# One tile shape, 64 rows by 32 columns, for all products of the attention heads

### What does this kernel compute?

```python
def attn(x, Wq, Wk, Wv, Wo):            # B, T, d = 2, 2048, 256; h = 16 heads, dh = 16
    v = _log_map(mu, x)
    q = proj_h(v @ Wq.T)                # (B, h, T, dh)
    k = proj_h(v @ Wk.T)
    vv = jnp.transpose((v @ Wv.T).reshape(B, T, h, dh), (0, 2, 1, 3))
    sc = (-jnp.einsum('bhqi,bhki->bhqk', q[..., :1], k[..., :1])
          + jnp.einsum('bhqc,bhkc->bhqk', q[..., 1:], k[..., 1:])) / dh ** 0.5
    at = jax.nn.softmax(sc, axis=-1)
    out = jnp.einsum('bhqk,bhkc->bhqc', at, vv)
    out = jnp.transpose(out, (0, 2, 1, 3)).reshape(B, T, d)
    return _project(_exp_map(mu, out @ Wo.T))

x = x + _layernorm(attn(_layernorm(x), Wq, Wk, Wv, Wo))
x = x + _layernorm(ffn(_layernorm(x), W_r, W_k, W_v, mu_r, mu_k))
```

### Which lines change?

All products of the heads take tiles of 64 rows by 32 columns. A score product and a group product of 128 columns become four of 32 columns. The value product of 128 rows becomes two of 64 rows; the upper half of the keys adds up in bank 6, the lower in bank 7, so a head takes both banks. VectorE transposes both, adds the 17 used columns of each group, and goes on as before. The value products of a head's block 0, which stood at the end of block 1, now stand in block 2, ahead of the scores of block 3, and those of block 1 follow them in the same block.

```diff
@@ -138,6 +139,7 @@
         shift_row = sb("shift_row", [KB, P], F16)
         o_head = square[:, 0:2, :]
         o_turned = square[:, 2, :]
+        o_other = square[:, 3, :]
         o_tokens = o_turned.rearrange("p (j i) -> p j i", i=VW)
         rden = sb("rden", [P, KB])
 
@@ -173,8 +175,8 @@
         s_half, s_gsum, s_vhead, s_gps, s_gmax, s_shT, s_shrow = map(
             sem, ("s_half", "s_gsum", "s_vhead", "s_gps", "s_gmax", "s_shT", "s_shrow"))
         s_shift = [sem(f"s_shift{n}") for n in range(2)]
-        s_scores, s_exp, s_pv, s_turned, s_rden, s_divided, s_out = map(
-            sem, ("s_scores", "s_exp", "s_pv", "s_turned", "s_rden", "s_divided", "s_out"))
+        s_scores, s_exp, s_pv, s_summed, s_turned, s_rden, s_divided, s_out = map(
+            sem, ("s_scores", "s_exp", "s_pv", "s_summed", "s_turned", "s_rden", "s_divided", "s_out"))
         s_dims = [sem(f"s_dims{n}") for n in range(2)]
 
         e_wo, e_woc, e_ss = map(sem, ("e_wo", "e_woc", "e_ss"))
@@ -887,8 +889,13 @@
             def divide(g, m):
 
                 dve.wait_ge(s_pv, g * KB + KB)
-                nc.vector.transpose(o_turned, ps[:, 6 + m % 2, :]).then_inc(s_turned, 1)
+                nc.vector.transpose(o_turned, ps[:, 6, :])
+                nc.vector.transpose(o_other, ps[:, 7, :]).then_inc(s_turned, 1)
                 dve.wait_ge(s_turned, g + 1)
+                nc.vector.tensor_tensor(o_tokens[:, :, 0:DH + 1], o_tokens[:, :, 0:DH + 1],
+                                        o_other.rearrange("p (j i) -> p j i", i=VW)[:, :, 0:DH + 1],
+                                        ALU.add).then_inc(s_summed, 1)
+                dve.wait_ge(s_summed, g + 1)
                 nc.vector.reciprocal(rden[:, :], o_tokens[:, :, DH:DH + 1].rearrange("p j o -> p (j o)")
                                      ).then_inc(s_rden, 1)
                 dve.wait_ge(s_rden, g + 1)
@@ -1147,8 +1154,11 @@
 
                 f, q0 = j // CB % 2, j // (2 * CB) * CT + j % CB * P
                 rows = slice(f * HALF, f * HALF + SHIFT_AT)
-                return nc.tensor.matmul(ps[:, bank, :], qT[m % 3][rows, q0:q0 + P], group_sums[rows, :],
-                                        start=True, stop=True)
+                for c in range(QUARTERS):
+                    last = nc.tensor.matmul(ps[c * VW:(c + 1) * VW, bank, :],
+                                            qT[m % 3][rows, q0 + c * VW:q0 + (c + 1) * VW], group_sums[rows, :],
+                                            start=True, stop=True)
+                return last
 
             def first_scores(n):
 
@@ -1212,8 +1222,10 @@
                 after(pe, s_exp, g * (2 * KB) + (kb * 2 + half - 1))
                 for n in range(2):
                     rows = slice(n * HALF, (n + 1) * HALF)
-                    last = nc.tensor.matmul(ps[:, half * 2 + n, :], kT[m % 3][rows, kb * P:(kb + 1) * P],
-                                            qT[m % 3][rows, half * CT:(half + 1) * CT], start=True, stop=True)
+                    for c in range(QUARTERS):
+                        k0 = kb * P + c * VW
+                        last = nc.tensor.matmul(ps[c * VW:(c + 1) * VW, half * 2 + n, :], kT[m % 3][rows, k0:k0 + VW],
+                                                qT[m % 3][rows, half * CT:(half + 1) * CT], start=True, stop=True)
                 last.then_inc(s_scores, 1)
 
             def weigh(g, m, kb):
@@ -1221,11 +1233,14 @@
                 pe.wait_ge(s_exp, g * (2 * KB) + (kb * 2 + 2))
                 if kb == 0:
                     pe.wait_ge(s_vhead, g + 1)
-                    after(pe, s_turned, g - 1)
-
-                for c in range(QC):
-                    last = nc.tensor.matmul(ps[c * VW:(c + 1) * VW, 6 + m % 2, :], v_head[:, m % 2, kb, :],
-                                            probs[:, (m * KB + kb) % RING, c * CT:(c + 1) * CT], start=(kb == 0), stop=(kb == KB - 1))
+                    after(pe, s_turned, g)
+
+                for n in range(2):
+                    rows = slice(n * HALF, (n + 1) * HALF)
+                    for c in range(QC):
+                        last = nc.tensor.matmul(ps[c * VW:(c + 1) * VW, 6 + n, :], v_head[rows, m % 2, kb, :],
+                                                probs[rows, (m * KB + kb) % RING, c * CT:(c + 1) * CT],
+                                                start=(kb == 0), stop=(kb == KB - 1))
                 last.then_inc(s_pv, 1)
 
             def out_product(c, bank):
@@ -1248,13 +1263,15 @@
                         pe.wait_ge(s_q[(m + 1) % 3], loaded)
                     if G_FIRST <= kb < G_FIRST + PAIRS and not last:
                         group_scores(g + 1, m + 1, kb - G_FIRST)
+                    if kb == 2:
+                        weigh(g, m, 0)
                     if kb + 1 < KB:
                         scores(g, m, kb + 1, 0)
                     elif not last:
                         scores(g + 1, m + 1, 0, 0)
-                    if kb > 0:
+                    if kb > 1:
                         weigh(g, m, kb - 1)
-                    elif not first:
+                    elif kb == 0 and not first:
                         weigh(g - 1, m - 1, KB - 1)
                     if kb == G_FIRST + PAIRS and not last:
                         turn_max(g + 1, m + 1, 4)
```

More of the change, by code:

```diff
@@ L45 @@
 KT = D // P
+QUARTERS = P // 32
 PARTS = 2
```

### Where does the old version spend its time?

One profiled execution on the slowest core, in us unless ns is written; L12 is line 12 of the kernel. 1 busy time (PEld: TensorE's weight loads), 2 busy tenths in 40 slices (PEclk: granted clock), 3 DMA queues, 4 the chain that ended last, 5 costly groups with the idle time before them and its releaser, 6 DMA issues.

```text
span 1320.0 us, 20058 instructions
## 1 busy us (share of the span) xinstructions
PE 1169.5 (89%) x7584; PEld 349.5 (26%) x7584; DVE 666.5 (50%) x1176; ACT 1134.5 (86%) x1386; POOL 104.8 (8%) x98
## 2 busy tenths in 40 slices
PE   0998979999999999999999999999999999868794
PEld 0544412212122212121221222221212212336563
DVE  6663434444444444444444444444444444597988
ACT  3564489999999999999999999999999998647572
POOL 2233310000000000000000000000000000010113
PEclk9998989999999999999999999999999999989898
DMA  5123211111111101111111111101101100000003
GB/s 185 50 76 97 64 41 29 29 30 37 36 35 32 29 28 29 29 29 29 30 38 36 36 31 28 29 29 29 29 28 31 37 20 8 0 5 1 0 17 112
DMA packets 37287, 49.09 MB, mean 37 GB/s; under 512 B 8775, under 2 KB 27079, under 8 KB 37191
## 3 DMA queue, kind: packets, MB, share of 16 engines
q1 hardware_dynamic: 37191, 47.81, 12.6%
HBM read 30.87 MB, written 12.58 MB: 33 GB/s over the span
## 4 chain that ended last, share of the span: by engine, by line
ACT 38%; issue 29%; PE 17%; DVE 13%; POOL 1%; SPq 1%; DMA 1%; ACTq 0%; DVEq 0%; POOLq 0%
ACT work L544 35%; PE ps L1227 5%; PE ps L1215 4%; PE ps L1109 3%; PE ps L1116 3%; DVE stats L652 3%; DVE work L1003 1%; DVE v_sb L964 1%; DVE y_sb L964 1%; DVE y_sb L696 1%; DVE v_sb L881 1%; DMA k_parts<-parts 1%; PE ps L1136 1%; POOL k_two L337 1%; PE ps L1172 0%
## 5 line engine op out<-in xcount | busy, mean ns | idle before, releaser
L544 ACT ACTIVATE work<-ps 128x1024 f32<-128x1024 f32 x1024 | 960.5, 1023 | 24.8 <-PE ps L1215 22.3
L1227 PE MATMUL ps<-work,v_head 128*32 128x512 f32 x4096 | 547.3, 606 | 0.1
L788 DVE TENSOR_REDUCE group_max<-ps 128x2 f32<-128x1024 f32 x248 | 304.1, 1226 | 216.6 <-PE ps L1150 216.6
L1215 PE MATMUL ps<-q_two,k_two 64*128 64x512 f16 x1408 | 273.4, 389 | 43.3 <-ACT work L544 33.8
L1215 PEld LDWEIGHTS ps<-q_two,k_two 64*128 64x128 f16 x1408 | 67.6, 93 | 441.2 <-ACT work L544 403.4
L890 DVE STREAM_TRANSPOSE square<-ps 128x512 f32<-128x512 f32 x32 | 22.9, 717 | 247.3 <-PE ps L1227 247.3
L1215 PE MATMUL ps<-parts 64*128 64x512 f16 x640 | 123.9, 386 | 14.8 <-ACT work L544 12.0
L1227 PEld LDWEIGHTS ps<-work,v_head 128*32 128x32 f32 x4096 | 80.7, 108 | 119.1 <-issue 118.0
L350 POOL TENSOR_TENSOR v_head<-v_sb,one_col 128x256 f32<-128x256 f32 x32 | 19.6, 614 | 887.5 <-PE ps L1227 887.5
L1215 PEld LDWEIGHTS ps<-parts 64*128 64x128 f16 x640 | 30.9, 92 | 196.7 <-ACT work L544 181.5
L1150 PE MATMUL ps<-group_sums,q_two 63*128 63x512 f16 x352 | 70.6, 379 | 7.0 <-DMA q_two<-q_parts 5.2
(11 more groups left out here) (144 smaller groups left out, 836.8 us busy)
## 6 DMA issues: line engine op xcount, KB each, us to landing
k_two<-k_parts SPq DMA_DIRECT2D x44, 128.0 KB
x_sb<-in_x SPq DMA_DIRECT2D x8, 512.0 KB, 7.9
y_sb<-square SPq DMA_DIRECT2D x128, 32.0 KB, 2.4
out<-y_sb SPq DMA_DIRECT2D x8, 512.0 KB, 2.9
q_parts<-parts SPq DMA_DIRECT2D x16, 240.0 KB, 2.4
k_parts<-parts SPq DMA_DIRECT2D x16, 240.0 KB, 2.4
k_two<-k_parts SPq DMA_DIRECT2D x44, 64.0 KB
q_two<-q_parts SPq DMA_DIRECT2D x44, 64.0 KB
```

The costliest lines, as they stand in the source:

```text
L544: nc.scalar.activation(probs[:, (m * KB + kb) % RING, half * 2 * CT:(half + 1) * 2 * CT].rearrange("p (a q) -> p a q", a=2), ps[:, half * ...
L788: nc.vector.tensor_reduce(group_max[:, m % 2, j:j + CB + 1:CB], ps[:, 4:6, :], AX_X, ALU.max).then_inc(s_gmax, 1)
L1215: last = nc.tensor.matmul(ps[:, half * 2 + n, :], kT[m % 3][rows, kb * P:(kb + 1) * P], qT[m % 3][rows, half * CT:(half + 1) * CT], start= ...
L1227: last = nc.tensor.matmul(ps[c * VW:(c + 1) * VW, 6 + m % 2, :], v_head[:, m % 2, kb, :], probs[:, (m * KB + kb) % RING, c * CT:(c + 1) * ...
```

### How fast was the old version?

| what | before |
|---|---|
| time, median of 3 runs | 1323.84 us (1322.32 to 1324.8) |
| the profiled execution's own time | 1321.74 us |
| its span in the trace | 1320.0 us |
| mean granted clock of TensorE | 0.982 |
| TensorE (PE) busy | 1169.5 us, 89% |
| PE weight loads (PEld), beside PE | 349.5 us, 26% |
| ScalarE (ACT) busy | 1134.5 us, 86% |
| VectorE (DVE) busy | 666.5 us, 50% |
| GpSimd (POOL) busy | 104.8 us, 8% |

### What was expected?

The prediction took a loop through TensorE and ScalarE to bound the kernel, and summed 1324 - 20 + 12 + 1 = 1317 us. It predicted 1316 us, 8 times in 10 between 1285 and 1352.

### Did it help?

Faster: a run takes 1.5% less time than it did.

The changed kernel takes 1303.01 us (median of 4 runs, 1302.18 to 1304.1) against 1323.08 us of the kernel before on the same chip: a ratio of 0.9848, with a 95% interval of 0.9831 to 0.9865. It is 20.1 us faster.

A forecast was written before the change was run, and what follows sets the result against it.

The forecast's parts named there:

- What bounds the kernel: Inside the heads: a loop through TensorE and ScalarE, 1.7 us of TensorE in a cycle of two blocks, about 3.7 us.
- The changes of shape: On TensorE, two switches a block between the 64x128 and 128x32 shapes go away, an estimated 0.1 us saved at each.
- What the small products give back: Four times as many score instructions and weight loads cost perhaps half the saving, leaving 0.04 us a block, 20 us over 512.
- The cap: ScalarE can't go much faster than about 0.90 us per exponential, which caps the gain near 25 us.
- Two value products in one block: In block 2, the second value product delays half 1's scores by about 0.4 us, 12 us over 31 heads.
- The second transpose and the addition: VectorE pays 0.72 us a head for the transpose; only the last head puts both, about 1.3 us, on the path.
- The feared slower end: Eight small tiles start one behind another, scores take 0.5 us not 0.39; about 1360 us; chance of slower overall 0.37.
- The two mis-sized terms: The shape saving net of small-product costs, 20 us over 512 blocks, and block 2's two value products, costing 12 us.

### Why was the prediction wrong?

The direction was right and so was the mechanism; the sizes of its terms were not. It forecast 8 us of gain (1316 us), and the kernel gained 20.1 us (1303.01 us). The main cause of the gain is that the score products and the value products have the same shape in rows and in columns, so that the two changes of shape around every value product are gone. TensorE's run from the scores of half 0 over the value products to the scores of half 1 fell from 1.32 us (0.32 + 1.00) to 1.08 us (0.22 + 0.86). Neither part does this alone: narrow scores and group products alone made the kernel 16 us slower (1339.59 against 1323.64 us), and with the split values, both banks and the new order but wide scores and group products it was 16 us slower too (1339.76 us). In both the step after the values stayed at 1.00 to 1.02 us. The new order alone cost 9.6 us (1333.27 us).

Point by point:

- **What bounds the kernel.** The prediction saw a loop through ScalarE and TensorE, one pass in two blocks, behind two engines that both look full. That holds for the kernel before: a pass takes 3.74 us (scores of half 0 at 603.29 and at 607.03). With 0.24 us less it would take 3.50 us (an estimate), less than four exponentials at ScalarE's floor of 0.903 us, which are 3.61 us. So in most blocks of the changed kernel, where exponentials start every 0.903 us, ScalarE itself sets the pace, and only part of the 0.24 us comes through.
- **The changes of shape.** The prediction counted 0.1 us for each of two in a pass. The steps shortened by 0.10 and 0.14 us, 0.24 us a pass, with the small products already in place.
- **What the small products give back.** This is the step that failed. The prediction took half of the saving off again for the many small score products and loads: "That leaves some 0.04 us a block, 20 us over 512 blocks" (0.2 us in two blocks, less half, is 0.05 us a block and 26 us). With the order held the same, the shapes, with the second bank's work in it, are worth 1333.27 - 1303.01 = 30.3 us, or 0.06 us a block. The limit is ScalarE's floor: 3.74 - 3.61 = 0.13 us in two blocks. The cost of small products is real (16 us with narrow scores and group products alone), but it shows where TensorE's part of the loop still sets the pace.
- **The cap.** ScalarE's floor of about 0.90 us for each exponential was right (0.903 measured), but the cap was worked out too low. It rests on 50 us over 54 exponentials, 0.93 us each; the 54 count those that the ends of the stretch cut, and a head of 30.24 us with 32 of them gives 0.945 us. Against 32 x 0.903 = 28.9 us that leaves 1.34 us a head, over 31 heads 42 us and not 25.
- **Two value products in one block.** Put at 12 us. With the old shapes it measured 9.6 us. In the changed kernel the exponentials there take 0.15 us longer (1.96 against 1.81), which over 31 heads is an estimate of 5 us; that the shorter steps around value products are why is argued and not run by itself. So this term, too, was oversized for the kernel that was forecast.
- **The second transpose and the addition.** Put at 1.3 us on the end. The stretch after the last transpose's start grew by 1.0 us. VectorE's 33 us more of busy time cost nothing else, as long as a head's first value product stands one block later: with it put back, TensorE waited 0.62 us a head for the transposes and the kernel took 1325.51 us.
- **The feared slower end.** Eight small products were feared to start one behind another. Eight score products take 0.41 us and two took 0.39, so this did not happen.

The two mis-sized terms point the same way: forecast -20 and +12; measured about -30 and +9.6 with the old shapes' price for the order, or, if the price of the order is the 5 us read from the changed kernel, about -25 and +5. Either way the sum is the measured -20 us and not -8.

The Trainium skill's page "TensorEngine Tiling (Array Packing)", section "Key Properties", says that going to another tiling mode drains TensorE. This case agrees where it can be seen: the step after the value products is 1.00 to 1.02 us with another shape behind and 0.86 us with the same. The Trainium skill's page "TensorE: Matmul & The Clock Gate", section "Measured speedup vs the span model", gives about 4 ns for each further tile run side by side. The trace is near it: six further score tiles cost 0.02 us, about 3 ns each.

### What carries over to other kernels?

When two kinds of small products alternate on TensorE, give them the same rows and columns, even at the price of more instructions and of an extra addition; half of that change can cost more than it brings. The runs show this for one common shape of scores and values, 64 rows by 32 columns. Count only the changes of shape that the limiting loop runs through, since others hide in a wait that is there anyway. And when both engines look full, measure the distance between starts in an undisturbed stretch: it gives the floor, and with it the largest gain to be had.

### What was not expected of the hardware?

- A change of shape is paid in part as a weight load that doesn't run ahead. With one shape the loads of the scores began 0.16 us ahead of their matmuls, 0.05 us after the exponential that held them back had ended and while value products on the same partitions were still running (load at 606.22, values 605.52 to 606.56). Before, that load came 0.44 us or more after the exponential's end, with its matmuls. It is not a matter of narrow tiles: between scores and group products that both had 128 columns, loads ran 0.22 us ahead in the kernel before, and the step was 0.23 us, where it was 0.34 us with scores of 32 columns ahead of group products of 128.
- The new order alone costs 9.6 us, narrow scores and group products alone 16 us, and the split values 6.5 us on top of the new order (1339.76 - 1333.27). That would add up to 32 us. Together they gain 20 us, so 52 us lie in how they act on each other.
- Two group products of 128 columns or eight of 32 columns in half of the blocks make no difference in time (1303.5 and 1303.01 us), though the first put two more changes of shape into each such block.
